# Eight-core cross attention and expert layer: the reciprocal of the softmax row sums moves from DVE to POOL

## The chip, the cores and the metric

The kernel runs on the 8 cores of one Trainium2 chip. Each core computes one of the 8 sequences, with the same program, and no core waits for another. The time is that of the slowest core, in device microseconds (us).

## The reference

For each sequence (1024 tokens of 512 values) and a context of the same shape:

```python
# layer norm, then banded cross attention, 16 heads of 32
q, k, v = norm(x) @ Wq + bq, ctx @ Wk + bk, ctx @ Wv + bv
scores = q @ k.T / sqrt(32);  scores = where(|key - query| <= 128, scores, -1e9)
probs = softmax(scores)                     # exp(s - max) / sum
x = x + (probs @ v) @ Wo + bo
# layer norm, then 16 experts, the 4 best per token
y = norm(x);  g = sigmoid(y @ expert_sel.T);  keep the top 4, divide by their sum
x = x + sum_e g_e * (relu(y @ keys_e) @ values_e)
```

## The kernel before

The attention is cut into 128 **units**: one head of one tile of 128 queries. Because of the band a unit has at most 384 keys (256 at the ends of the sequence). Two units in a row, 2p and 2p+1, are a **pair**; there are 64 pairs. A unit goes through these steps:

- `score`: PE multiplies `stack_q` by `stack_k` into a PSUM bank (L963).
- `mask`: DVE subtracts the window, negates, and keeps the row maximum `neg_max` in one instruction, with a short read of its accumulator behind it (both L787).
- `exp`: ACT writes `probs` and the row sums `row_sum` (L673, again with a read of the accumulator).
- `invert`: DVE takes the reciprocal of the two row sums of a pair into `row_inv` (L796), once per pair.
- `norm`: POOL multiplies the unit's `probs` by its `row_inv` (L618).
- `turn`: PE transposes the scaled `probs` in two or three pieces of 128 (L975). DVE or ACT moves them to `probs_t` (L463, L461).
- `pv`: PE multiplies by the values (L993).

All five engines walk one list of steps, `all_steps()`, and each issues the steps that are its own, in that order, with waits on semaphores between. The order is written out as **slots**: unit s has its score in slot s, its mask a slot later while three banks are used for scores, its turn in slot s + 8 (`LAG`). The invert and both norms of a pair are put two slots behind its second mask:

```python
    for s in range(UNITS):
        put(s, ("score", s))
        put(mask_slot(s), ("mask", s))
        if s % 2:
            put(mask_slot(s) + 2, ("invert", s // 2), ("norm", s - 1), ("norm", s))
```

`probs`, `row_sum` and `row_inv` have 10 buffers (`RING`), the masked scores three (`NSM`). Before the attention (to about 80 us) stand the projections; beside it the remaining ones, from slot 77 on the output projection (L1011), a second layer norm and the router, and from about 207 us the experts (L1055 and L1077). Beside the norms POOL computes low parts: of Wo in two halves (`wo_lo`, L605, in the middle of the attention), of each expert's `keys_lo` and `values_lo` (L636), and the layer norms' inverse deviation as a power of minus one half (L610 `ln_rs`, L629 `rs`, one column each).

Of the kernel before, what the change touches and what calls it, by code (L numbers as in the profile page):

```python
# [5 lines left out]
ALU = mybir.AluOpType  # L6
# [7 lines left out]
P = 128  # L14
# [27 lines left out]
RING = 10  # L42
# [212 lines left out]
def build_kernel(nc, x, ctx_in, wq, bq, wk, bk, wv, bv, wo, bo, sel, keys, values, route_scale, out):  # L255
# [12 lines left out]
    def nth(*item):  # L268

        return ordinal[item]  # L270

    with ExitStack() as whole:
        def sem(name):
            return whole.enter_context(nc.semaphore(name))

        def always(name, shape, dt=F32):
            return whole.enter_context(nc.sbuf_tensor(name, shape, dt))
# [4 lines left out]


        ident, half_neg = always("ident", [P, P]), always("half_neg", [P, 1])
        window = always("window", [P, 3 * P])
        scale_col = always("scale_col", [P, 1])
        sel_w = [always(f"sel_{n}", [P, C, P], F32R) for n in ("hi", "lo")]
        v_all = always("v_all", [P, NT, D])
        neg_max, row_sum, row_inv = (always(n, [P, RING]) for n in ("neg_max", "row_sum", "row_inv"))
# [73 lines left out]
        scores, masked, exped = sem("scores"), sem("masked"), sem("exped")  # L363
        inverted, normed, transposed = sem("inverted"), sem("normed"), sem("transposed")
# [12 lines left out]
        def weight_number(name, half):  # L377
            return WEIGHTS.index(name) * 2 + half
# [28 lines left out]
        def unit(u):  # L407

            tile, h = divmod(u, HG)
            st, t = divmod(tile, TB)  # L410
            return st, t, st // GROUPS * TB + t, h

        def keys_of(tile):

            return (P if tile == 0 else 0), (2 * P if tile == NT - 1 else 3 * P)
# [17 lines left out]
        def moved_by_act(u):  # L433

            return u % 2 == 0 or prep_slot(0) <= u + LAG < prep_slot(7)
# [29 lines left out]
        def raw_number(what, n):  # L465
            return nth("raw", what, n) - 1

        with nc.Block() as block:
# [114 lines left out]
            @block.gpsimd  # L583
            def _(pool):
                pool.memset(half_neg[:], -0.5)
                pool.memset(ident[:], 0.0).then_inc(pool_own, 1)
                pool.memset(window[:], 0.0).then_inc(pool_own, 1)

                pool.wait_ge(pool_own, 2)
                pool.affine_select(out=ident[:], in_=ident[:], compare_op=ALU.not_equal, fill=1.0, base=0,  # L590
                                   pattern=[[-1, P]], channel_multiplier=1).then_inc(ident_ready, 1)

                pool.affine_select(out=window[:], in_=window[:], compare_op=ALU.is_ge, fill=MASKED, base=0,
                                   pattern=[[1, 3 * P]], channel_multiplier=-1).then_inc(pool_own, 1)
                pool.wait_ge(pool_own, 3)
                pool.affine_select(out=window[:], in_=window[:], compare_op=ALU.is_ge, fill=MASKED, base=2 * P,
                                   pattern=[[-1, 3 * P]], channel_multiplier=1).then_inc(window_ready, 1)
                for it in items:
                    kind, args = it[0], it[1:]
                    if kind == "weight" and args[0] != "k":  # L600
                        name, half = args
                        part = slice(half * RAW_HALF, (half + 1) * RAW_HALF)
                        number = weight_number(name, half)
                        pool.wait_ge(weight_hi, number + 1)
                        pool.tensor_tensor(w[name][1][:, part], raw_weight[:, number % 2],  # L605
                                           w[name][0][:, part].bitcast(F32), ALU.subtract).then_inc(weight_lo_pool, 1)
                    elif kind == "ln_rstd":
                        t = args[0]
                        pool.wait_ge(stats_done, nth("ln_stats", t))
                        pool.tensor_tensor(ln_rs[:, t % 2, :], ln_mv[:, t % 2, 1:2], half_neg[:],  # L610
                                           ALU.pow).then_inc(rstd_done, 1)
                    elif kind == "norm":
                        u = args[0]
                        lo, hi = keys_of(unit(u)[2])
                        p = probs[:, u % RING, lo:hi]

                        pool.wait_ge(inverted, u // 2 + 1)
                        pool.tensor_scalar(p, p, row_inv[:, u % RING:u % RING + 1], 1.0,  # L618
                                           ALU.mult, ALU.mult).then_inc(normed, 1)
                    elif kind == "res_bias":  # L620
                        t = args[0]
                        if t == 0:
                            pool.wait_ge(got_const, 48)
                        pool.wait_ge(xn_ready, nth("ln_apply", t))
                        pool.tensor_tensor(x_in[:, t, :], x_in[:, t, :], bias_o[:], ALU.add).then_inc(res_ready, 1)
                    elif kind == "ln3_rstd":
                        blk, t = args
                        pool.wait_ge(stats3, nth("ln3_stats", blk, t))
                        pool.tensor_tensor(rs2[:, t % 2, :], mv2[:, t % 2, 1:2], half_neg[:],  # L629
                                           ALU.pow).then_inc(rstd3, 1)  # L630
                    elif kind == "split":
                        what, n = args
                        number = raw_number(*args)

                        pool.wait_ge(split_hi, number + 1)
                        pool.tensor_tensor(split_w[what][1][:, n % 2, :], raw_expert[:, number % NRAW, :],  # L636
                                           split_w[what][0][:, n % 2, :].bitcast(F32),
                                           ALU.subtract).then_inc(split_lo, 1)
# [73 lines left out]
            def _(dve):  # L712
# [11 lines left out]
                for it in items:  # L724
                    kind, args = it[0], it[1:]
                    if kind == "weight" and args[0] == "k":
                        _, half = args
                        part = slice(half * RAW_HALF, (half + 1) * RAW_HALF)
                        dve.wait_ge(weight_hi, weight_number("k", half) + 1)
# [47 lines left out]
                    elif kind == "mask":  # L777
                        u = args[0]
# [4 lines left out]
                        if u >= NSM:  # L783
# [4 lines left out]
                                                 in0=bank[score_ring(u)][:, lo:hi], in1=window[:, lo:hi],  # L788
                                                 scale=-SCALE, scalar=BIG, op0=ALU.add, op1=ALU.min,
                                                 accum_out=neg_max[:, u % RING:u % RING + 1]).then_inc(masked, 1)  # L790
                    elif kind == "invert":
                        u = 2 * args[0]
                        if u >= RING:
                            dve.wait_ge(normed, u + 2 - RING)
                        dve.wait_ge(exped, u + 2)
                        dve.reciprocal(row_inv[:, u % RING:u % RING + 2],  # L796
                                       row_sum[:, u % RING:u % RING + 2]).then_inc(inverted, 1)
                    elif kind == "turn" and not moved_by_act(args[0]):
                        move_turned(dve, args[0])
                    elif kind == "o_lo":  # L800
# [303 lines left out]
```

## Time and profile before

| what | us |
|---|---|
| median of the 3 timed runs | 457.06 |
| lowest and highest of them | 436.65 and 466.24 |
| span of the profiled execution, slowest core (core 2) | 434.4 |
| spans of the 8 cores in that execution | 422.9 to 434.4 |
| PE, DVE, ACT and POOL busy, core 2 | 397.4, 235.8, 197.4, 188.8 |

The profiled execution is told by its span, from the first to the last instruction of a core. Some 2 us lie between it and the lowest timed run, 436.65, which is the one it belongs with. The other two runs are 20 and 30 us longer. Matmuls are pipelined, and a busy PE is not a PE at its peak. The attention runs from 79 to 270 us of the span.

### The profile page before, as it was taken

What the parts mean: (1) busy time and instruction counts of PE and PEld (TensorE: products, weight loads), DVE (VectorE), ACT (ScalarE), POOL (GpSimd) and SP (SyncE); (2) the same over time, 40 slices, a digit from 0 to 9 for tenths busy, and PEclk for the clock granted to TensorE, in tenths of its full rate; (3) what the DMA queues carried; (4) which work ended last, traced back from release to release, by engine and by line L of the source; (5) the groups of instructions that cost most, each with busy time, mean ns of one, the idle gap of its engine ahead of it and who ended that gap; (6) DMA issues with size and microseconds to landing.
All of it is one profiled execution on the core that took longest, in us unless ns stands there. A gap on an engine that the chain in (4) does not pass through costs nothing.

```text
span 434.4 us, 6712 instructions; the slowest of 8 cores (422.9 to 434.4 us)
## 1 busy us (share of the span) xinstructions
PE 397.4 (91%) x2092; PEld 302.6 (70%) x2092; DVE 235.8 (54%) x641; ACT 197.4 (45%) x480; POOL 188.8 (43%) x232
## 2 busy tenths in 40 slices
PE   3896598799999999976899999999899999999996
PEld 2775486586766567754577777688688888888885
DVE  3456847267778896788655463356345422222223
ACT  3334211267777995675676653213323323333320
POOL 1053534044444974354455753233344445444431
PEclk9998989699999999999999999999999999999999
DMA  7996368677866895605422328412525656454632
GB/s 196 304 252 219 97 193 144 201 129 191 217 124 177 181 227 126 139 26 149 116 72 75 84 81 225 120 29 71 145 72 147 165 183 186 147 146 145 146 98 97
DMA packets 46643, 63.46 MB, mean 146 GB/s; under 512 B 4320, under 2 KB 20704, under 8 KB 46608
## 3 DMA queue, kind: packets, MB, share of 16 engines
q1 hardware_dynamic: 46608, 63.03, 54.9%
q8 instruction: 17, 0.28, 0.3%
q14 instruction: 18, 0.15, 0.1%
HBM read 50.37 MB, written 12.65 MB: 145 GB/s over the span
## 4 chain that ended last, share of the span: by engine, by line
PE 73%; DVE 10%; DMA 9%; issue 4%; ACT 2%; POOL 1%; SPq 1%; DVEq 0%; ACTq 0%; POOLq 0%
PE bank L1055 20%; PE bank L1077 19%; PE bank L975 7%; PE bank L940 6%; PE bank L1011 5%; PE bank L963 5%; PE bank L993 4%; DMA k_scratch<-qk_stage 3%; DMA stack_k<-k_scratch 3%; PE bank L948 2%; DVE neg_scores L787 2%; DMA c_in<-ctx_dram 2%; PE bank L1029 1%; DVE qk_stage L760 1%; DMA q_scratch<-qk_stage 1%
## 5 line engine op out<-in xcount | busy, mean ns | idle before, releaser
L618 POOL TENSOR_SCALAR probs<-probs,row_inv 128x384 f32<-128x384 f32 (+1 forms) x128 | 70.2, 562 | 72.2 <-DVE row_inv L796 72.2
L673 ACT ACTIVATE probs<-neg_scores,neg_max 128x384 f32<-128x384 f32 (+1 forms) x128 | 75.0, 587 | 32.9 <-DVE neg_max L787 32.0
L787 DVE CUSTOM_DVE_ANT_0 neg_scores<-bank,window 128x384 f32<-128x384 f32 (+1 forms) x128 | 63.9, 516 | 21.5 <-PE bank L963 19.8
L636 POOL TENSOR_TENSOR keys_lo<-raw_expert,keys_hi 128x512 fp32r<-128x512 f32 x32 | 41.7, 1303 | 77.9 <-ACT keys_hi L703 77.9
L872 DVE SCALAR_TENSOR_TENSOR gated_f<-bank,gate_sb 128x512 f32<-128x512 f32 x32 | 22.1, 691 | 79.4 <-PE bank L1055 72.2
L975 PE MATMUL bank<-ident,probs 128*128 128x128 f32 x352 | 60.9, 277 | 1.6 <-ACT probs_t L461 0.5
L963 PE MATMUL bank<-stack_k,stack_q 96*128 96x384 f32 (+1 forms) x128 | 48.3, 385 | 7.6 <-DVE neg_max L787 3.9
L709 ACT CAST gated_hi<-gated_f 128x512 fp32r<-128x512 f32 x32 | 19.8, 620 | 77.1 <-DVE gated_f L872 77.1
L1055 PE MATMUL bank<-x_t_hi,keys_hi 128*128 128x512 f32 x128 | 52.2, 408 | 0.0
L975 PEld LDWEIGHTS bank<-ident,probs 128*128 128x128 f32 x352 | 43.2, 140 | 12.7 <-DVE probs_t L463 6.2
L1077 PE MATMUL bank<-values_hi,gated_hi 128*128 128x512 f32 x128 | 51.3, 401 | 0.0
L1055 PE MATMUL bank<-x_t_hi,keys_lo 128*128 128x512 f32 x128 | 50.0, 391 | 0.0
L1077 PE MATMUL bank<-values_hi,gated_lo 128*128 128x512 f32 x128 | 49.9, 390 | 0.0
L1055 PE MATMUL bank<-x_t_lo,keys_hi 128*128 128x512 f32 x128 | 49.9, 390 | 0.0
L1077 PE MATMUL bank<-values_lo,gated_hi 128*128 128x512 f32 x128 | 49.9, 390 | 0.0
L636 POOL TENSOR_TENSOR values_lo<-raw_expert,values_hi 128x512 fp32r<-128x512 f32 x32 | 41.7, 1303 | 16.7 <-ACT values_hi L703 16.3
L461 ACT COPY probs_t<-bank 128x384 f32<-128x384 f32 (+1 forms) x69 | 30.7, 444 | 25.7 <-PE bank L975 25.5
L963 PEld LDWEIGHTS bank<-stack_k,stack_q 96*128 96x128 f32 x128 | 24.4, 192 | 25.4 <-DVE neg_max L787 14.2
L463 DVE COPY probs_t<-bank 128x384 f32<-128x384 f32 (+1 forms) x59 | 30.7, 520 | 15.1 <-PE bank L975 14.9
L703 ACT CAST values_hi<-raw_expert 128x512 fp32r<-128x512 f32 x32 | 19.9, 621 | 30.3 <-PE bank L1077 29.0
L878 DVE TENSOR_TENSOR gated_lo<-gated_f,gated_hi 128x512 fp32r<-128x512 f32 x32 | 23.5, 735 | 16.9 <-ACT gated_hi L709 16.6
L1055 PEld LDWEIGHTS bank<-x_t_hi,keys_hi 128*128 128x128 f32 x128 | 24.0, 188 | 9.1 <-issue 4.8
(119 smaller groups left out, 685.2 us busy)
## 6 DMA issues: line engine op xcount, KB each, us to landing
raw_expert<-L_ffn_keys_dram SPq DMA_DIRECT2D x32, 256.0 KB, 3.8
raw_expert<-L_ffn_values_dram SPq DMA_DIRECT2D x32, 256.0 KB, 2.6
gate_sb<-gate_scratch SPq DMA_DIRECT2D x32, 256.0 KB, 3.9
stack_k<-k_scratch SPq DMA_DIRECT2D x24, 320.0 KB, 9.8
stack_q<-q_scratch SPq DMA_DIRECT2D x24, 256.0 KB, 6.3
k_scratch<-qk_stage SPq DMA_DIRECT2D x8, 512.0 KB, 4.7
q_scratch<-qk_stage SPq DMA_DIRECT2D x8, 512.0 KB, 5.2
c_in<-ctx_dram SPq DMA_DIRECT2D x4, 512.0 KB, 8.9
```

Of the source, the lines that this page charges most:

```text
L461: eng.copy(dst, src).then_inc(pt_by_act, 1)
L463: eng.tensor_copy(dst, src).then_inc(pt_by_dve, 1)
L618: pool.tensor_scalar(p, p, row_inv[:, u % RING:u % RING + 1], 1.0, ALU.mult, ALU.mult).then_inc(normed, 1)
L636: pool.tensor_tensor(split_w[what][1][:, n % 2, :], raw_expert[:, number % NRAW, :], split_w[what][0][:, n % 2, :].bitcast(F32), ALU.subtr ...
L673: act.activation(probs[:, u % RING, lo:hi], neg_scores[:, u % NSM, lo:hi], ACT.Exp, bias=neg_max[:, u % RING:u % RING + 1], scale=-1.0, ac ...
L787: dve.tensor_tensor_reduce(out=neg_scores[:, u % NSM, lo:hi], in0=bank[score_ring(u)][:, lo:hi], in1=window[:, lo:hi], scale=-SCALE, scala ...
L878: dve.tensor_tensor(gated_w[1][:, n % 2, :], gated_f[:], gated_w[0][:, n % 2, :].bitcast(F32), ALU.subtract).then_inc(gated_lo, 1)
L940: last = pe.matmul(dst[:], w[q][a][:, c, g * P:g * P + P], src[s][:, c, half * BLK:(half + 1) * BLK], start=(m == 0), stop=(m == 3 * C - 1))
L963: pe.matmul(bank[score_ring(u)][:, lo:hi], stack[st % 2]["q"][0:3 * DK, h, t * P:t * P + P], stack[st % 2]["k"][0:3 * DK, h, col + lo:col ...
L975: last = pe.transpose(bank[turn_ring(u)][:, col:col + P], probs[:, u % RING, col:col + P], ident[:])
L1055: last = pe.matmul(hidden_bank[:], split_w["keys"][a][:, n % 2, c * P:c * P + P], x2_t[blk][s][:, c, :], start=(c == 0 and m == 0), stop=( ...
L1077: last = pe.matmul(bank[t][:], gated_w[a][:, n % 2, t * P:t * P + P], split_w["values"][v][:, n % 2, :], start=(e == 0 and m == 0), stop=( ...
```

## The change

The step `invert` leaves DVE's branch of the program and becomes one of POOL's: a TENSOR_TENSOR of two columns with the operation power and a tile of minus ones. The scaling behind it waits for it by the same semaphore `inverted` as before, now between two instructions of POOL. DVE's wait for `normed` in front of the reciprocal is gone, as POOL works in order. The list of steps is the same.

```diff
+        minus_one = always("minus_one", [P, 2])
...
+                pool.memset(minus_one[:], -1.0)
...
+                    elif kind == "invert":
+                        u = 2 * args[0]
+                        pool.wait_ge(exped, u + 2)
+                        pool.tensor_tensor(row_inv[:, u % RING:u % RING + 2], row_sum[:, u % RING:u % RING + 2],
+                                           minus_one[:], ALU.pow).then_inc(inverted, 1)
...
-                    elif kind == "invert":
-                        u = 2 * args[0]
-                        if u >= RING:
-                            dve.wait_ge(normed, u + 2 - RING)
-                        dve.wait_ge(exped, u + 2)
-                        dve.reciprocal(row_inv[:, u % RING:u % RING + 2],
-                                       row_sum[:, u % RING:u % RING + 2]).then_inc(inverted, 1)
```

The order on POOL around the two halves of Wo, in the middle of the attention, before the change (the x4 between them are units 48 to 51, the x24 begin with unit 52; what an instruction waits for stands in brackets):

```order
33 L618 TENSOR_SCALAR probs<-probs,row_inv 128x384 [waits inverted] x12
34 L605 TENSOR_TENSOR wo_lo<-raw_weight,wo_hi 128x1024 [waits weight_hi]
35 L618 TENSOR_SCALAR probs<-probs,row_inv 128x256 [waits inverted] x4
36 L605 TENSOR_TENSOR wo_lo<-raw_weight,wo_hi 128x1024 [waits weight_hi]
37 L618 TENSOR_SCALAR probs<-probs,row_inv 128x384 [waits inverted] x24
```

The same place on POOL after the change:

```order
77 L607 TENSOR_TENSOR wo_lo<-raw_weight,wo_hi 128x1024 [waits weight_hi]
78 L617 TENSOR_TENSOR row_inv<-row_sum,minus_one 128x2 [waits exped]
79 L625 TENSOR_SCALAR probs<-probs,row_inv 128x256 [waits inverted] x2
80 L617 TENSOR_TENSOR row_inv<-row_sum,minus_one 128x2 [waits exped]
81 L625 TENSOR_SCALAR probs<-probs,row_inv 128x256 [waits inverted] x2
82 L607 TENSOR_TENSOR wo_lo<-raw_weight,wo_hi 128x1024 [waits weight_hi]
83 L617 TENSOR_TENSOR row_inv<-row_sum,minus_one 128x2 [waits exped]
84 L625 TENSOR_SCALAR probs<-probs,row_inv 128x384 [waits inverted] x2
85 L617 TENSOR_TENSOR row_inv<-row_sum,minus_one 128x2 [waits exped]
86 L625 TENSOR_SCALAR probs<-probs,row_inv 128x384 [waits inverted] x2
```

Each pair of scalings has a power ahead of it, behind whatever POOL had in its queue already.

On DVE, at the same place, before the change (the masks of units 50, 51 and 52; the reciprocal is that of units 48 and 49):

```order
223 L787 ISA neg_scores,neg_max<-bank,window 128x256 [waits scores,exped]
224 L787 ISA neg_max 128x1
225 L463 COPY probs_t<-bank 128x384 [waits transposed,pv_done]
226 L796 RECIPROCAL row_inv<-row_sum 128x2 [waits exped,normed]
227 L787 ISA neg_scores,neg_max<-bank,window 128x256 [waits scores,exped]
228 L787 ISA neg_max 128x1
229 L787 ISA neg_scores,neg_max<-bank,window 128x384 [waits scores,exped]
230 L787 ISA neg_max 128x1
231 L463 COPY probs_t<-bank 128x384 [waits transposed,pv_done]
```

And after it:

```order
199 L794 ISA neg_scores,neg_max<-bank,window 128x256 [waits scores,exped]
200 L794 ISA neg_max 128x1
201 L464 COPY probs_t<-bank 128x384 [waits transposed,pv_done]
202 L794 ISA neg_scores,neg_max<-bank,window 128x256 [waits scores,exped]
203 L794 ISA neg_max 128x1
204 L794 ISA neg_scores,neg_max<-bank,window 128x384 [waits scores,exped]
205 L794 ISA neg_max 128x1
206 L464 COPY probs_t<-bank 128x384 [waits transposed,pv_done]
```

The mask of unit 51 no longer stands behind an instruction that waits for ACT's exponentials of units 48 and 49; nothing else of DVE's order has moved.

## Rows read from the trace of the kernel before

**Rows 1.** The page: busy time, and the chain that ended last.

```profile
PE 397.4 (91%) x2092; PEld 302.6 (70%) x2092; DVE 235.8 (54%) x641; ACT 197.4 (45%) x480; POOL 188.8 (43%) x232
...
PE 73%; DVE 10%; DMA 9%; issue 4%; ACT 2%; POOL 1%; SPq 1%; DVEq 0%; ACTq 0%; POOLq 0%
```

**Rows 2.** Core 2 by stretch: length, busy PE, PEld, DVE, ACT, POOL, clock, DMA.

```profile
79.00:143.00 64.00, 62.28 (x380) 46.42 (x384) 43.54 (x159) 43.70 (x130) 26.39 (x49) 0.95 0.69 162
143.00:165.00 22.00, 21.15 (x163) 12.63 (x163) 19.95 (x75) 21.27 (x66) 17.87 (x27) 1.00 0.96 214
165.00:209.00 44.00, 37.23 (x240) 27.11 (x239) 34.26 (x126) 27.07 (x81) 19.65 (x32) 1.00 0.45 108
```

**Rows 3.** Groups of instructions by line, 79 to 262 us.

```profile
L618 POOL TENSOR_SCALAR probs<-probs,row_inv 128x384 f32<-128x384 f32 (+1 forms) x128 | 70.2, 562 | 72.2 <-DVE row_inv L796 72.2
...
L796 DVE RECIPROCAL row_inv<-row_sum 128x2 f32<-128x2 f32 x64 | 10.1, 159 | 3.3 <-ACT probs L673 2.6 <-issue 0.3
```

**Rows 4.** POOL in order of time, 142 to 163 us: start, length, what, idle before.

```profile
142.81 2.37 POOL L605 TENSOR_TENSOR wo_lo<-raw_weight,wo_hi 128x1024 fp32r<-128x1024 f32 x1 [0.38 <-ACT wo_hi L651]
145.16 1.84 POOL L618 TENSOR_SCALAR probs<-probs,row_inv 128x256 f32<-128x256 f32 x4
146.97 2.38 POOL L605 TENSOR_TENSOR wo_lo<-raw_weight,wo_hi 128x1024 fp32r<-128x1024 f32 x1
149.31 3.40 POOL L618 TENSOR_SCALAR probs<-probs,row_inv 128x384 f32<-128x384 f32 x6
152.87 1.14 POOL L618 TENSOR_SCALAR probs<-probs,row_inv 128x384 f32<-128x384 f32 x2 [0.15 <-DVE row_inv L796]
...
157.62 1.15 POOL L618 TENSOR_SCALAR probs<-probs,row_inv 128x384 f32<-128x384 f32 x2 [0.47 <-DVE row_inv L796]
159.24 1.14 POOL L618 TENSOR_SCALAR probs<-probs,row_inv 128x384 f32<-128x384 f32 x2 [0.47 <-DVE row_inv L796]
```

**Rows 5.** PE and then ACT in order of time, near the end of that stretch.

```profile
162.26 0.49 PE L975 MATMUL bank<-ident,probs 128*128 128x128 f32 x3
162.69 0.64 PE L993 MATMUL bank<-probs_t,v_all 128*32 128x256 f32 x8
165.88 0.50 PE L1011 MATMUL bank<-wo_hi,o_t_hi 128*128 128x512 f32 x1 [0.40 <-DVE o_t_lo L803]
...
157.17 0.60 ACT L673 ACTIVATE probs<-neg_scores,neg_max 128x384 f32<-128x384 f32 x1
158.78 0.60 ACT L673 ACTIVATE probs<-neg_scores,neg_max 128x384 f32<-128x384 f32 x1
159.29 0.19 ACT L673 ACTIVATION_READ_ACCUMULATOR probs<-neg_scores,neg_max 128x1 f32 x1
```

**Rows 6.** The powers of one column, their next neighbour, and POOL's own handover.

```profile
L629 POOL TENSOR_TENSOR rs<-mv,half_neg x8: 547/548/928, 171.0 to 301.9; 128x1 f32<-128x1 f32 x8
...
40.30 2.39 POOL L605 TENSOR_TENSOR wv_lo<-raw_weight,wv_hi 128x1024 fp32r<-128x1024 f32 x1
61.99 1.30 POOL L625 TENSOR_TENSOR x_in<-x_in,bias_o 128x512 f32<-128x512 f32 x1
...
1.56 0.29 POOL L590 TENSOR_SCALAR_AFFINE_SELECT ident<-ident 128x128 f32<-128x128 f32 x1 [0.24 <-POOL window L587]
```

**Rows 7.** DVE in order of time at two places.

```profile
98.53 0.15 DVE L796 RECIPROCAL row_inv<-row_sum 128x2 f32<-128x2 f32 x1
98.60 0.53 DVE L787 CUSTOM_DVE_ANT_0 neg_scores<-bank,window 128x384 f32<-128x384 f32 x1
...
143.33 0.17 DVE L796 RECIPROCAL row_inv<-row_sum 128x2 f32<-128x2 f32 x1 [0.92 <-ACT probs L673]
143.47 0.42 DVE L787 CUSTOM_DVE_ANT_0 neg_scores<-bank,window 128x256 f32<-128x256 f32 x1
```

**Rows 8.** The chain that ended last: first and last of 13 reciprocals in it.

```profile
96.39 0.15 DVE row_inv L796
216.29 0.16 DVE row_inv L796
```

**Rows 9.** What PE waited for, 79 to 262 us: us in total, times, longest.

```profile
PE bank L963 <- DVE neg_max L787: 3.9, 8, 1.0
PE bank L963 <- DMA stack_k<-k_scratch: 3.1, 1, 3.1
PE bank L1021 <- DVE x_t_lo L831: 2.4, 2, 1.4
PE bank L1041 <- DVE gates_own L859: 1.1, 1, 1.1
```

## The prediction, made before the changed kernel ran

> **What bounds the kernel now.** I read the page first. PE is busy for 397.4 of 434.4 us, and the chain that ended last is PE for 73% and DVE for 10%; POOL has 1% [rows 1]. So DVE's time is worth something only where that 10% lies, and POOL's is worth nothing as long as it stays off the chain. The list of PE's waits says the same: DVE's masks and layer norm stand in it, POOL doesn't stand in it at all [rows 9].
>
> Then I cut the attention into stretches, because an average hides who is last [rows 2]. From 79 to 143 us PE has 62.3 of 64 us, DVE and ACT about 43.6 each, POOL 26.4. From 143 to 165 us everything is tight at once: PE 21.15, ACT 21.27, DVE 19.95 and POOL 17.87 of 22 us. From 165 to 209 us DVE (34.3 of 44) and PE take turns. The one stretch in which POOL could become the bound is the second, and there it is because of the two halves of `wo_lo`, 2.37 and 2.38 us, between the scalings [rows 4]. For the rest of the attention POOL waits for the reciprocal for 72.2 us in all [rows 3], so it has room.
>
> **What goes from DVE.** 64 reciprocals of 0.159 us, 10.1 us busy, and 3.3 us of idle time before them [rows 3]. Little of that lies on the path. The chain holds 13 of the 64 [rows 8]; at their printed 0.04 to 0.16 us they add up to 1.5 us. And the next instruction doesn't wait for the end of a reciprocal: the mask behind one began 0.07 us after it [rows 7]. So 13 x 0.07 = 0.9 us is my value for the gain, and 1.5 us its upper end. The idle time is another matter: at 143.33 us DVE had stood 0.92 us for ACT's exponential, with a mask queued behind [rows 7]. That mask may now go ahead. But this largest case lies in the stretch where ACT has next to no idle time [rows 2] and where POOL decides after the change (below). I take nothing for them.
>
> A page of the Trainium skill has another figure here: the GPSIMD Engine Reference, section 3.1, gives a DVE instruction some 156 ns of dispatch. With that for each of the 13 the gain would be 2.0 us in place of 0.9. The row, with 0.07 us from one start to the next, decides against it.
>
> **What comes to POOL.** 64 powers on two columns. No row shows one. The nearest is the same operation on one column, `rs`: 0.548 us in the median [rows 6]. The second column costs between nothing and as much as the first one's own work. For that I separate the fixed part: a TENSOR_TENSOR of 1024 columns takes 2.39 us, one of 512 takes 1.30, so a column is 2.1 ns and 0.21 to 0.23 us is left for none; the power of one column then has 0.32 us of its own. Hence 0.55 to 0.87 us for two columns; I take 0.70, between the ends, as nothing in the trace says whether columns overlap. After the power, the first scaling waits for it by a semaphore. POOL's own handover shows once, as 0.24 us [rows 6]; the ordinary pitch without one is nothing, so 0.06 to 0.24, and I take 0.10. Together **c = 0.80 us per pair**, with ends of 0.61 and 1.11.
>
> On latency this is harmless in most places. The scaling is no longer behind DVE's queue, and it has a wide margin: the turn follows 8 slots behind the score. The margin is narrow where PE, ACT and POOL run tight.
>
> **The stretch from 142.8 us, counted through on POOL.** From `wo_lo` at 142.81 us POOL's work before the scaling of unit 66 (begun at 159.24) is: `wo_lo` to 145.16; four short scalings, 1.84; `wo_lo`, 2.34; then units 52 to 66 at 0.567 us each (3.40 for six) [rows 4]. The eight pairs 52 to 67 are 8 x 1.13. Without any idle time that is 142.81 + 2.35 + 1.84 + 2.34 + 9.04 = 158.4 us for the end of unit 67, and 157.8 for unit 66. Today POOL gets there at 159.8, since it idles 0.47 us per pair, ACT giving a pair only every 1.61 us (157.17 to 158.78) [rows 4, 5]. PE turns unit 66 at 162.26 [rows 5], so there are 2.4 us of slack.
>
> With the change ten powers stand in that sequence (two pairs between the halves, eight behind). Unit 66 is ready at 157.8 + 10c + 0.1, against 162.26: PE is late by **10c - 4.3 us**. A pair then takes POOL 1.13 + 0.80 = 1.93 us against ACT's 1.61, so POOL stays without idle time right through, and the earlier masks bring nothing. With c = 0.80 PE is 3.7 us late; with the ends, 1.8 and 6.8. What is queued behind on PE is the product with the values at 162.69 and then the output projection at 165.88 us [rows 5], both on the chain. From there on layer norm, router and experts follow in sequence, so I let nothing of the delay be taken back. After unit 70 the slack is over 5 us again. In the experts' part POOL splits `keys_lo` and `values_lo` among the scalings, and PE waited for neither [rows 9]; two or three powers per expert don't reach that.
>
> **Sum.** -0.9 + 3.7 = **+2.8 us**, with ends of 1.8 - 1.5 = +0.3 and +6.8. On the profiled execution: 434.4 to about 437.2 us of span, or 436.65 to 439.5 of time. The median of the three runs shown, 457.06, becomes 459.9. The three runs lie 30 us apart, so that the median of a few runs of the changed kernel may fall near 439 or near 460 with the same program; the change itself is 0.6%. A difference under 2%, some 9 us, is about what a measurement of this kernel can't tell from none.
>
> **Rivals.**
>
> *Hidden.* A power of two columns is so cheap that POOL never becomes the bound: that needs c under 0.43. For it speaks that POOL idled 72 us for this reciprocal [rows 3]; against it, that one column already takes 0.548 us [rows 6]. Then only DVE's gain is left, 457.06 - 0.9 = 456.2. It is also what comes out if the delay at 162 us is made up later. 0.15. The GPSIMD Engine Reference of the Trainium skill, section 4.1, would lead here: elementwise work with two inputs is about twice as slow on GPSIMD as on VectorE. Twice 0.159 is 0.32, c would be 0.42 and the delay below zero. The powers of one column at 0.548 us speak against that rule for a power.
>
> *DVE was the bound.* All that leaves DVE comes off: 10.1 + 3.3 = 13.4 us, 443.7. For it speaks DVE's 19.95 of 22 us in the tight stretch [rows 2], and masks queued behind a wait; against it, the 13 short pieces in the chain [rows 8]. 0.04.
>
> *POOL is the bound by far.* The power costs over 1.3 us. This can come about if two columns take twice the whole of one, 1.10, and if it is held up besides: one of the eight `rs` took 0.928 in place of 0.547 us [rows 6], 0.38 more. c = 1.10 + 0.38 = 1.48 gives 10 x 1.48 - 4.3 - 0.9 = +9.6 us, 466.7. It decides from c = 1.44 on. Against it: such a hold-up shows in one or two of eight, and the scalings in the tight stretch are all even. 0.10.
>
> **How the numbers follow.** The forecast has 0.71. Faster by over 2%: 0.04, the second rival. Slower by over 2%: 0.10, the third. Within 2%: 0.71 + 0.15 = 0.86. For the range I take the cases within 2%, on the lowest of the runs as on the highest: from 436.65 - 1.1 = 435.5 to 466.24 + 1.8 = 468, which holds the third rival on the median too.
>
> **What the changed profile would show.** A power of 0.55 to 0.87 us, 64 times, and the scaling 0.06 to 0.24 us behind it. POOL without idle time from the first `wo_lo` to about unit 67, pairs 1.7 to 2.1 us apart. PE waiting for `probs` of POOL some five to ten times between the second `wo_lo` and the output projection, 3 to 4 us in total, and nowhere else. The output projection begins about 3 us later, measured from the first `wo_lo`. DVE busy for 10 us less and with hardly any wait for ACT ahead of its masks. What would prove me wrong: a power outside of those bounds; POOL late at other units, such as behind `keys_lo`; DVE's masks so much earlier that PE gains where I gave it nothing; or a fall of the granted clock, 1.00 in this stretch [rows 2], when PE waits in small pieces.

## The result, and the profile after

The changed kernel's four runs have a median of 441.0 us (437.58 to 444.1). The kernel before has one more run now and a median of 446.86 (435.3 to 466.24). The ratio of changed to before is **1.013, with an interval of 1.0074 to 1.0186**: 1.3% slower, or 5.7 us, and 3.2 us at the least. It leaves out executions in the chip's slower state, as the 457.06 and 466.24 us of the kernel before, on which the forecast's absolute level of 459.9 rested. Two further measurements of the same kernel, below, give 1.012 and 1.0071.

The page of the kernel after, its slowest core being core 3. First the busy times, then the chain that ended last, by engine; they answer to [rows 1].

```profile
PE 396.1 (91%) x2092; PEld 301.9 (69%) x2092; DVE 231.2 (53%) x577; ACT 197.5 (45%) x480; POOL 233.1 (53%) x297
...
PE 65%; DMA 12%; DVE 10%; POOL 7%; issue 4%; ACT 1%; SPq 1%; DVEq 0%; ACTq 0%; POOLq 0%
```

POOL has 44.3 us more work and has come into the chain, from 1% to 7%. DVE's share of the chain is the 10% that it was. Its busy time fell by 4.6 us only (core 2 before, core 3 now; core 3 before has the same 235.8). The 64 reciprocals had been 10.1 us, but part of that overlapped with their neighbours. From here on before and after are compared on core 3.

The power itself, in the view of POOL's instructions by line: count, shortest, median and longest in ns.

```profile
L617 POOL TENSOR_TENSOR row_inv<-row_sum,minus_one x64: 684/699/708, 80.6 to 260.4; 128x2 f32<-128x2 f32 x64
```

0.70 us, the value taken. POOL in order of time, from the first low part of Wo on, core 3 after; this answers to [rows 4]:

```profile
139.19 2.38 POOL L607 TENSOR_TENSOR wo_lo<-raw_weight,wo_hi 128x1024 fp32r<-128x1024 f32 x1
141.53 0.70 POOL L617 TENSOR_TENSOR row_inv<-row_sum,minus_one 128x2 f32<-128x2 f32 x1
142.34 0.93 POOL L625 TENSOR_SCALAR probs<-probs,row_inv 128x256 f32<-128x256 f32 x2
...
144.93 2.36 POOL L607 TENSOR_TENSOR wo_lo<-raw_weight,wo_hi 128x1024 fp32r<-128x1024 f32 x1
...
156.79 0.70 POOL L617 TENSOR_TENSOR row_inv<-row_sum,minus_one 128x2 f32<-128x2 f32 x1
157.59 1.15 POOL L625 TENSOR_SCALAR probs<-probs,row_inv 128x384 f32<-128x384 f32 x2
158.70 0.70 POOL L617 TENSOR_TENSOR row_inv<-row_sum,minus_one 128x2 f32<-128x2 f32 x1
159.49 1.14 POOL L625 TENSOR_SCALAR probs<-probs,row_inv 128x384 f32<-128x384 f32 x2
```

A power begins 0.81 us before the scaling behind it (141.53 to 142.34), or 0.80 (156.79 to 157.59), and a pair takes 1.91 us (156.79 to 158.70). There is no idle time in brackets any more. The last pair shown is units 64 and 65, behind the ninth power since `wo_lo`; unit 66 follows at 161.40. PE's turn of unit 64, first in the kernel before, where `wo_lo` began at 140.06, then in the changed one with what follows:

```profile
157.37 0.55 PE L975 MATMUL bank<-ident,probs 128*128 128x128 f32 x3
```

```profile
160.22 0.52 PE L975 MATMUL bank<-ident,probs 128*128 128x128 f32 x3 [0.56 <-POOL probs L625]
...
162.30 0.49 PE L975 MATMUL bank<-ident,probs 128*128 128x128 f32 x3
...
165.86 0.50 PE L1011 MATMUL bank<-wo_hi,o_t_hi 128*128 128x512 f32 x1 [0.34 <-DVE o_t_lo L803]
```

The last turn that waits for POOL is that of unit 64. It comes 21.03 us after the first `wo_lo` (160.22 - 139.19), before it was 17.31, so 3.7 us later. Unit 66, at 162.30, has no wait of its own any more. The output projection begins 26.67 us after the first `wo_lo`; before it was 23.07, on core 3 as on core 2 (165.88 - 142.81, [rows 4, 5]). The chain of waits through that stretch, core 3 after, start and length:

```profile
139.23 2.35 POOL wo_lo L607
...
156.82 0.68 POOL row_inv L617
157.50 0.09 issue
157.59 1.15 POOL probs L625 x2
158.73 0.67 POOL row_inv L617
159.41 0.09 issue
159.49 0.59 POOL probs L625
160.09 0.14 issue
160.22 0.52 PE bank L975 x3
```

For 21 us the chain is POOL and nothing else, then PE, with some DVE just ahead of the output projection. The 0.09 us of "issue" is POOL waiting for its own power. What PE waited for, 79 to 262 us, core 3 after (us, times, longest); it answers to [rows 9]. The five waits for POOL lie between 142.96 and 160.22 us, the first of them before the second `wo_lo`:

```profile
PE bank L975 <- POOL probs L625: 4.8, 5, 1.7
PE bank L963 <- DVE neg_max L794: 2.9, 6, 1.1
```

The same stretches on core 3, before and then after: length, busy PE, PEld, DVE, ACT, POOL, granted clock, DMA.

```profile
140.06:163.13 23.07, 21.81 (x166) 12.93 (x164) 20.83 (x78) 22.34 (x68) 18.93 (x28) 1.00 0.85 195
163.13:204.45 41.32, 34.95 (x227) 25.39 (x228) 31.70 (x118) 24.79 (x73) 18.19 (x30) 1.00 0.47 112
```

```profile
139.19:165.86 26.67, 21.44 (x164) 13.85 (x156) 19.65 (x63) 22.21 (x66) 25.49 (x39) 0.94 0.88 199
165.86:207.27 41.41, 34.97 (x228) 25.40 (x228) 31.36 (x107) 24.98 (x73) 27.50 (x44) 1.00 0.45 99
```

POOL is busy for 25.5 of 26.7 us, the same PE and ACT work stands in a longer stretch, and the next stretch is the same length within 0.1 us. The granted clock of the tight stretch is 0.94 in the mean, where it was 1.00: it was at the lower of its two levels, 1.2 in place of 2.4 GHz, for a part from 150.4 us on, after PE had waited for POOL twice for 1.6 to 1.7 us. That costs nothing here. On the two cores of the repeats below where the clock stayed at 1.00 the stretch took 26.66 and 26.67 us.

### The profile page after: what moved, and what is told of

The parts are those of the page before. It is cut to its first block, busy times and chain, and to the rows that moved or that the text cites. A ratio compares the mean times of both kernels' runs of the same rounds, so it can differ in the third digit from the quotient of the medians.

```text
span 435.8 us, 6654 instructions; the slowest of 8 cores (424.4 to 435.8 us)
## 1 busy us (share of the span) xinstructions
PE 396.1 (91%) x2092; PEld 301.9 (69%) x2092; DVE 231.2 (53%) x577; ACT 197.5 (45%) x480; POOL 233.1 (53%) x297
## 4 chain that ended last, share of the span: by engine, by line
PE 65%; DMA 12%; DVE 10%; POOL 7%; issue 4%; ACT 1%; SPq 1%; DVEq 0%; ACTq 0%; POOLq 0%
PE bank L1055 18%; PE bank L1077 17%; PE bank L975 6%; PE bank L940 6%; PE bank L1011 5%; PE bank L963 4%; PE bank L993 4%; DMA k_scratch<-qk_stage 3%; POOL probs L625 3%; DMA stack_k<-k_scratch 2%; DMA c_in<-ctx_dram 2%; PE bank L948 2%; POOL row_inv L617 2%; DMA raw_expert<-L_ffn_keys_dram 2%; DVE neg_scores L794 1%
## 5 line engine op out<-in xcount | busy, mean ns | idle before, releaser
L625 POOL TENSOR_SCALAR probs<-probs,row_inv 128x384 f32<-128x384 f32 (+1 forms) x128 | 71.1, 568 | 6.3
L975 PE MATMUL bank<-ident,probs 128*128 128x128 f32 x352 | 62.0, 281 | 6.3 <-POOL probs L625 4.8
L617 POOL TENSOR_TENSOR row_inv<-row_sum,minus_one 128x2 f32<-128x2 f32 x64 | 44.7, 699 | 20.1 <-ACT probs L680 20.0
L963 PEld LDWEIGHTS bank<-stack_k,stack_q 96*128 96x128 f32 x128 | 24.4, 191 | 21.1 <-DVE neg_max L794 9.4
```

The lines of the kernel that those rows point to most:

```text
L617: pool.tensor_tensor(row_inv[:, u % RING:u % RING + 2], row_sum[:, u % RING:u % RING + 2], minus_one[:], ALU.pow).then_inc(inverted, 1)
L963: pe.matmul(bank[score_ring(u)][:, lo:hi], stack[st % 2]["q"][0:3 * DK, h, t * P:t * P + P], stack[st % 2]["k"][0:3 * DK, h, col + lo:col ...
L975: last = pe.transpose(bank[turn_ring(u)][:, col:col + P], probs[:, u % RING, col:col + P], ident[:])
```

## The experiments

The cores run the same program without waiting for each other, so every trace has eight samples of each stretch. The start-up, to the first score, takes 66 to 81 us depending on core and execution. On cores where PE's granted clock fell within a stretch, that stretch can be longer, by up to some 4 us. So the shortest of the eight is taken for the length. All times below are starts of instructions in the profiled execution: S is the first score, W the first `wo_lo` on POOL, O the first matmul of the output projection, H the first of the experts.

| kernel | ratio to before (interval) | S to W | W to O | O to H | H to the end |
|---|---|---|---|---|---|
| before | | 60.87 | 23.07 | 41.29 | 227.04 |
| before again | 1.0007 (0.9972 to 1.0042) | 60.84 | 23.06 | 41.29 | 226.96 |
| changed | 1.013 (1.0074 to 1.0186) | 60.71 | 26.64 | 41.41 | 227.12 |
| changed, 2nd | 1.012 (1.0065 to 1.0175) | 60.80 | 26.63 | 41.41 | 227.16 |
| changed, 3rd | 1.0071 (1.0042 to 1.0099) | 60.78 | 26.64 | 41.39 | 227.61 |
| powers for pairs 24 to 33 only | 1.0081 (1.0042 to 1.0121) | 60.84 | 26.73 | 41.30 | 227.28 |
| powers for all but these | 0.9998 (0.9961 to 1.0035) | 60.77 | 22.55 | 41.40 | 227.12 |
| no reciprocal at all | 0.9947 (0.9916 to 0.9978) | 60.33 | 22.42 | 40.95 | 227.02 |
| each power twice | 1.03 (1.0245 to 1.0355) | 65.15 | 33.05 | 40.98 | 227.02 |
| changed, second half of Wo late | 1.0071 (1.0042 to 1.01) | 60.68 | 25.68 | 41.38 | 227.16 |
| before, second half of Wo late | 0.999 (0.9956 to 1.0023) | 60.85 | 23.04 | 41.29 | 227.14 |
| one power for four units | 1.0184 (1.015 to 1.0219) | 63.39 | 26.18 | 41.76 | 227.88 |
| powers only where POOL has room | 1.0003 (0.9976 to 1.0031) | 60.31 | 23.00 | 41.30 | 227.12 |

**The changed kernel again, three times in all.**

> The changed kernel once more, five rounds. Theory A (POOL is the bound between the first low part of Wo and the output projection, and nowhere else): the stretch from the first wo_lo on POOL to the first matmul of the output projection takes 26.7 us on every core (before: 23.1), all other stretches of the attention are within 0.3 us of before, and the ratio is 1.008 (3.6 of some 440 us), so that the 1.013 of the first measurement holds scatter of the start-up. Theory B (something besides the stretch costs another 2 us): the ratio stays at 1.011 to 1.015.

The stretches came out as in theory A, 26.6 us for W to O and the rest within 0.3 of before, but the ratio was 1.012, as theory B had it. So it was measured once more, beside the kernel before against itself.

> The changed kernel a third time, beside the kernel before measured against itself on the same chip. So far 1.013 and 1.012, while the stretches of the profiles add up to 3.6 us, 1.008. Theory A (the rest is scatter of the start-up, which the slowest of eight cores picks up): 1.006 to 1.011. Theory B (the kernel as timed loses 5 us or more): 1.011 to 1.015 again. In the profile the stretch from the first wo_lo to the output projection is 26.7 us once more.

> The kernel before against itself, to see what the comparison gives for no change at all: 0.997 to 1.003 if its intervals of half a per cent hold what they say; a value outside of that would mean that 1.012 and 1.008 can't be told apart.

This time 1.0071, with the narrowest interval of the three, and 1.0007 for no change. Weighted by their intervals the three give 1.009. The stretches of the first trace add up to +3.6 us, 1.008, which lies inside each of the three intervals (the other two traces: +3.7 and +4.2).

The spans of all eight cores, on record for every run of these two repeats, say where the rest of the 5 us is. Averaged over the cores of the runs that the ratio uses, the second measurement has 434.5 us against 430.7 and the third 432.7 against 429.2: +3.8 and +3.6 us, each within some 0.9. The slowest core alone, averaged over the same runs, gives +5.7 and +3.1. So the change costs 3.6 to 3.8 us, and what goes beyond is scatter in how far the slowest core lies behind the others. Whether that comes from the start-up or from the falls of the clock isn't separated.

**Which powers cost.** The step picks its engine by pair, with a semaphore for each engine; the scaling waits for the one that belongs to its pair.

```diff
+def on_pool(pair):
+    return 24 <= pair < 34
...
-                    elif kind == "invert":
+                    elif kind == "invert" and on_pool(args[0]):
...
+                        mine = on_pool(u // 2)
+                        pool.wait_ge(inverted if mine else inverted_dve,
+                                     sum(on_pool(p) == mine for p in range(u // 2 + 1)))
...
+                    elif kind == "invert" and not on_pool(args[0]):
```

The second kernel has `not 24 <= pair < 34`.

> Only ten pairs, 24 to 33, take their reciprocal as a power on POOL, those whose powers stand between the first wo_lo and the scaling of unit 66; the other 54 stay on DVE. Theory A: the whole cost is in these ten, the stretch from the first wo_lo to the output projection takes 26.5 to 26.8 us as with all 64 moved, ratio 1.008. Theory B (the cost is one of all powers, or of DVE's and POOL's queues elsewhere): 10 of 64, the stretch under 24 us and a ratio of 1.002.

> The other way round: 54 pairs take the power on POOL, pairs 24 to 33 the reciprocal on DVE. Theory A: the stretch from the first wo_lo to the output projection is back at 23.1 to 23.4 us, the rest gains or loses no more than 0.3 us, ratio 0.998 to 1.002. Theory B: 54 of 64 of the cost stay, ratio 1.007 or more.

Ten powers of 64 carry the whole loss: 26.73 us and 1.0081 with these ten alone, 22.55 us and 0.9998 with the other 54. The 22.55 is below the 23.1 to 23.4 that was expected: S to O together is 83.3 us, 0.6 less than before, as it is with pairs 22 and 23 on DVE too (the last experiment), where the gain stands ahead of W; here W itself is 0.4 us later. The stretch W to O on core 3, of the first and then of the second kernel:

```profile
136.92:163.66 26.74, 22.16 (x166) 14.01 (x165) 19.77 (x66) 22.59 (x68) 25.65 (x38) 0.94 0.88 194
```

```profile
137.48:160.55 23.07, 21.12 (x164) 12.71 (x157) 20.65 (x75) 21.93 (x66) 20.49 (x32) 1.00 1.04 209
```

With ten powers POOL is full, 25.65 of 26.74 us; without them it has 2.6 us left. (Core 3 of the second kernel isn't among the four cores with 22.55 to 22.58; the other four took 23.0 to 23.4 at a clock of 1.00 too, why isn't known.) In the list of what PE waited for on core 3, the first kernel has POOL in front, and the second doesn't have it at all:

```profile
PE bank L989 <- POOL probs L632: 4.1, 4, 1.7
```

```profile
PE bank L977 <- DVE neg_max L801: 3.2, 7, 1.1
```

**What relieving DVE is worth.**

```diff
-                    elif kind == "invert":
-                        ... (the power on POOL)
...
-                        pool.wait_ge(inverted, u // 2 + 1)
-                        pool.tensor_scalar(p, p, row_inv[:, u % RING:u % RING + 1], 1.0,
+                        pool.wait_ge(exped, u // 2 * 2 + 2)
+                        pool.tensor_scalar(p, p, row_sum[:, u % RING:u % RING + 1], 1.0,
```

> No reciprocal at all: the scaling multiplies by the row sum itself, right behind the exponentials. The reciprocal is left out, on DVE and on POOL. This is all that relieving DVE can give. Theory C (the prediction's gain of 0.9 us is real and was hidden by something): the attention from its first score to its last is 0.9 us or more shorter than before. Theory D (the reciprocals in the chain were only passed through, as PE has work that it can put into the time): under 0.3 us shorter, ratio 0.999 to 1.001.

The scaling takes the row sum as it is, so the result is no longer the reference's. Theory C: 0.9947, and the stretches are shorter by 0.54 (S to W), 0.65 (W to O) and 0.34 us (O to H), 1.5 us in all. POOL's scaling no longer waits for a reciprocal either, so 1.5 us is the most that relieving DVE can give; it is what the upper end of the forecast said. But the changed kernel has next to none of that, since a power takes the place: S to W is 0.16 us shorter than before and O to H 0.12 longer. In the first, POOL comes to `wo_lo` later by the powers just ahead of it: with pairs 22 and 23 left on DVE (the last experiment) S to W is 60.31 us, all of the gain, with 22 powers still on POOL before them. For the second, look at DVE beside the router. In the kernel without a reciprocal and then in the changed one, both on core 3; each fence ends with POOL at the same moment.

```profile
187.02 0.20 DVE L837 TENSOR_SCALAR exps<-exps 128x64 f32<-128x64 f32 x1
...
185.73 1.15 POOL L620 TENSOR_SCALAR probs<-probs,row_sum 128x384 f32<-128x384 f32 x2 [0.49 <-ACT probs L675]
187.64 0.93 POOL L620 TENSOR_SCALAR probs<-probs,row_sum 128x256 f32<-128x256 f32 x2 [0.77 <-ACT probs L675]
```

```profile
198.68 0.40 DVE L842 TENSOR_SCALAR exps<-exps 128x64 f32<-128x64 f32 x1
199.12 0.55 DVE L843 RECIPROCAL router<-exps 128x64 f32<-128x64 f32 x1
...
198.45 1.14 POOL L625 TENSOR_SCALAR probs<-probs,row_inv 128x384 f32<-128x384 f32 x2
```

POOL's scaling began 1.29 us ahead of this DVE instruction, and with the powers in its queue it begins 0.23 us ahead. So it now runs beside it, and the DVE instruction takes 0.40 in place of 0.20 us. A copy of `taken` a little later goes the same way, from 0.17 to 0.35. Together that is 0.38 of the 0.46 us between 40.95 and 41.41.

The lengthening is a wait for POOL. The instruction on `exps` runs twice on each of 8 cores in 13 traces. In the 112 cases in which nothing ran on POOL when it began it took 0.19 to 0.20 us. Beside a scaling it took 0.23 to 0.45, and always ended 0.05 us after that scaling, in the kernel before too (0.23). Beside a power it kept its 0.20 (two cases), and the reciprocal behind it took 0.55 us in all 208. Where the powers are doubled, the scalings fall so that these two DVE instructions stay at 0.20 to 0.26 and 0.16 to 0.19 us, and O to H is 40.98, as short as with no reciprocal. The page "SBUF — State Buffer" of the Trainium skill describes such a wait (section "SBUF: two separate sides"): DVE in a two-port mode or with two SBUF inputs and GpSimd take one pair of ports in turns. The traces agree for the scaling; which mode DVE was in they don't show.

**Twice the cost.**

```diff
+                        pool.tensor_tensor(spare_inv[:], row_sum[:, u % RING:u % RING + 2], minus_one[:], ALU.pow)
                         pool.tensor_tensor(row_inv[:, u % RING:u % RING + 2], ...
```

> The changed kernel with each power done twice, the first time into a tile that nobody reads. Theory A: the stretch from the first wo_lo to the output projection is a POOL chain, and its delay follows 10c - 4.3 us. With a power of 0.70 us, a second behind it at 0.66 and 0.10 us of handover c is 1.46, the delay 10.3 us, the stretch 33 to 34 us (23.1 before, 26.7 changed), ratio 1.023 to 1.026, the other stretches within 0.5 us. Theory B (POOL's load costs in proportion all over the attention, 3.6 us for 64 powers): 7.2 us in all, ratio 1.016, and a good part of it before the first wo_lo.

W to O is 33.05 us, 10.0 more than before, as theory A has it (33 to 34). What it missed is the part before W: 4.3 us more, and a ratio of 1.03 in place of 1.025. POOL in order of time in that kernel, on its slowest core, around the first `wo_lo`:

```profile
142.31 0.70 POOL L618 TENSOR_TENSOR spare_inv<-row_sum,minus_one 128x2 f32<-128x2 f32 x1
142.98 0.69 POOL L619 TENSOR_TENSOR row_inv<-row_sum,minus_one 128x2 f32<-128x2 f32 x1
143.77 1.15 POOL L627 TENSOR_SCALAR probs<-probs,row_inv 128x384 f32<-128x384 f32 x2
144.88 2.36 POOL L608 TENSOR_TENSOR wo_lo<-raw_weight,wo_hi 128x1024 fp32r<-128x1024 f32 x1
```

The second power begins 0.67 us after the first and c is 1.46. A pair takes POOL 2.57 us (142.31 to 144.88), and now POOL comes to `wo_lo` in arrears: the law 10c - 4.3 holds for the tight stretch alone, and with this c the pairs ahead of it join in.

**The low parts of Wo.** The same edit in both kernels:

```diff
-        put(WO_SLOT + 4 * half, ("weight", "o", half))
+        put(WO_SLOT + 21 * half, ("weight", "o", half))
```

> The changed kernel with the second half of Wo (ACT's high part and POOL's low part) taken 17 slots later, behind the scaling of unit 67; nothing else. Theory A: the low parts set POOL's arrears, and with 2.34 us less ahead of unit 66 the delay there is 10 x 0.8 - 4.3 - 2.3 = 1.4 us: the stretch falls from 26.7 to 24.4 to 24.9 us, ratio 1.003 to 1.004. Rival (POOL's rate per pair, 1.91 us against ACT's 1.61, is what costs, whatever stands before it): the stretch stays over 26 us.

> The kernel before with the second half of Wo 17 slots later, as the control for the same move in the changed kernel. Without the powers POOL has slack there, so theory A expects the stretch at 22.5 to 23.1 us (before 23.1) and a ratio of 0.998 to 1.000; if the move by itself costs or gives more, the other run has to be read against this one.

The control is as expected, 23.04 us and 0.999. In the changed kernel the stretch fell only to 25.68, where 24.4 to 24.9 was expected, and the ratio is 1.0071 in place of 1.003 to 1.004; the rival's "over 26" isn't right either. PE in order of time, slowest core, where the first `wo_lo` was at 141.22:

```profile
162.01 0.49 PE L975 MATMUL bank<-ident,probs 128*128 128x128 f32 x3
...
166.07 0.52 PE L975 MATMUL bank<-ident,probs 128*128 128x128 f32 x3 [1.63 <-POOL probs L625]
```

Unit 66's turn comes 20.8 us after W, 1.3 us later than before, as computed. But now `wo_lo` stands ahead of the scaling of unit 68, and unit 68 is turned before the output projection too. PE waits 1.63 us there. I had counted POOL's work up to one turn only; the next had become the late one. The low parts do set the arrears, but they must be done before the output projection, and all of POOL's work up to it counts.

**Fewer, wider powers.**

```diff
-        if s % 2:
-            put(mask_slot(s) + 2, ("invert", s // 2), ("norm", s - 1), ("norm", s))
+        if s % 4 == 3:
+            put(mask_slot(s) + 2, ("invert", s // 4), *[("norm", n) for n in range(s - 3, s + 1)])
```

The power takes four columns of `row_sum`, whose ring grows from 10 to 12.

> One power for the row sums of four units (four columns) in place of two powers for two each; the scalings of the first pair wait for the second pair. Theory A: one column took 0.55 us and two 0.70, so four take 1.00; five powers stand before unit 66 and cost 5 x 1.10 us, the delay is 1.2 us and the stretch 24.2 to 24.6 us, ratio 1.003. Rival (the wait for two more exponentials, 1.6 us, uses up the slack of the turns): the stretch over 25.5 us and new waits of PE for POOL elsewhere.

The price was right, the rest went to the rival. The power by line:

```profile
L618 POOL TENSOR_TENSOR row_inv<-row_sum,minus_one x32: 1011/1018/1027, 84.4 to 267.5; 128x4 f32<-128x4 f32 x32
```

But the ratio is 1.0184, the worst apart from the doubled power. What PE waited for on the slowest core, up to 210 us:

```profile
PE bank L976 <- POOL probs L626: 7.0, 9, 2.3
```

Its stretch W to O is 26.18 us, where 24.2 to 24.6 was expected, and S to W is 2.5 us longer than before. PE waits nine times in place of five: the first two units of four are ready later by the time of two more exponentials, and POOL stands idle for 42 us waiting for them. Less work for POOL doesn't help where the turn waits for the scaling.

**Powers only where POOL has room.** The choice by pair once more, with `not (22 <= pair < 34 or 42 <= pair < 49)`.

> The power on POOL only for the pairs that have room: pairs 22 to 33 (around the low parts of Wo) and 42 to 48 (beside the router) keep DVE's reciprocal, the other 45 are moved. Theory: no POOL chain, the stretch from the first wo_lo to the output projection at 22.5 to 23.1 us, the stretches around it not longer than before; 0.5 us won at best, ratio 0.997 to 1.000, so a version that is not slower than before, but no more than that.

23.00 us, S to W 0.56 shorter than before, O to H 41.30 as before, ratio 1.0003: as expected, not slower and not measurably faster.

## Why the prediction was wrong

The sign and the place were right, the size wasn't: +2.8 us, 0.6%, was forecast, and 1.3% measured, with 0.74% as the lower end. Taken with the repeats it is 0.9%, 3.9 us, and 3.6 to 3.8 us by the mean of the cores. By its own steps:

- *The power, c = 0.80.* Right: 0.699 us and 0.10 of handover. That the second column costs about half of the first one's own work, 0.15 of 0.32 us, holds for the third and fourth too: 0.55, 0.70, 1.02 for one, two and four.
- *The tight stretch, 10c - 4.3 = +3.7 us.* The mechanism is right and so is the size, +3.6 on every core: POOL was without idle time from the first `wo_lo` on, and the ten powers alone give the same. The unit is not the one that was counted. The sum looks at unit 66 only. The same sum for unit 64, turned at 160.12 us before, is one pair and one power shorter: 156.7 + 9c + 0.1 - 160.1 = 9c - 3.3, or +3.9 with c = 0.80, and in the trace it is unit 64 for which PE waits last. For c under about 1.0 unit 64 is the later one. That the two sums lie 0.2 us apart is luck.
- *-0.9 us for 13 reciprocals in the chain.* **This is the step that failed**, measured at about 0 (S to W -0.16, O to H +0.12). The chain of before was the wrong place to take it from. By the run without a reciprocal DVE's relief is worth up to 1.5 us. But 0.65 of that lies in the stretch that POOL decides after the change, where my own argument had taken away any gain; I had withheld it from the idle time but not from the short pieces. And 0.4 us each are used up before W, where the powers make `wo_lo` later, and beside the router, where DVE now waits for scalings. I had said that the powers' latency is harmless; it is so for the turns, not for what else stands in POOL's queue or runs beside it. The 0.07 us was also the smaller of two values: the second reciprocal in [rows 7] holds the mask back by 0.14.
- *Nothing is made up later.* Right: H to the end is 227.04 and 227.12 us.
- *The rest of the measured 5.7 us*, some 2 us, is in no stretch of the traces and not in the mean of the cores; it is scatter of the slowest one.
- *The signs.* Three of those named came otherwise. DVE was busy for 4.6 us less, not 10. Its masks still waited for ACT, 2.5 us in five waits by the view of their line on core 3, where it was 1.4 in four. PE waited 4.8 us for POOL, not 3 to 4. And the granted clock did fall in the tight stretch, at no cost.
- *The rivals.* "Hidden" and "DVE was the bound" are excluded by 26.7 against 23.1 us and by the 1.5 us without any reciprocal. The rule that such work is about twice as slow on GPSIMD (the GPSIMD Engine Reference of the Trainium skill, section 4.1) would have had a power at 0.32 us; 0.699 is 4.4 times the reciprocal's 0.159. "POOL by far" needed c = 1.44; the doubled power has it and costs 3%.

## What to carry to other kernels

An engine with 43% of its time in use can be the bound of one stretch: count its queue through from the last moment at which it is full, item by item, up to each instruction that another engine waits for, and not only to the first. Gains read from the chain of before hold only where the change leaves the chain as it is; where one term of a sum says that another engine now decides a stretch, strike every gain in that stretch from the other terms. A few stretches timed on all cores tell a change of 4 us in 440, and so does the mean of the eight cores, where the total of the slowest core needs several measurements.

## What was not expected of the hardware

A power on POOL takes 0.55 us for one column (the existing one, of -0.5) and, of -1, 0.70 for two and 1.02 for four: a fixed price with some 0.15 us a column. A scaling on POOL that waits for the power before it starts 0.10 us after that one's end, in all 64 pairs. And a DVE instruction of 0.20 us on 64 columns in SBUF that begins beside a scaling on POOL ends 0.05 us after that scaling, so that it takes up to 0.45, while the reciprocal behind it keeps its 0.55. A copy of 16 columns, 0.17 us alone, takes 1.25 beside a `values_lo` on POOL, in every kernel here.
